# Attention block: the transposed sums leave their PSUM bank through ScalarE, VectorE inverts them from SBUF, GpSimd forms the product

## The chip, the cores and the metric

The kernel runs on one core of a Trainium2 chip. The metric is the device time of one execution in microseconds (us). The four compute engines are called here PE (TensorE), ACT (ScalarE), DVE (VectorE) and POOL (GpSimd); SP is the engine that issues most transfers. Each takes its instructions strictly in program order, and waits on semaphores where the program says so.

## The reference

For x of 8 sequences (b) of 512 positions and 128 features:

```python
xn = _layernorm(x)
qkv = xn @ w_qkv;  Q, K = apply_rope(Q), apply_rope(K)      # 16 heads of 8
attn = softmax(where(causal, Q @ K.T * scale, NEG_INF))
s = (attn @ V) @ w_proj + b_proj
g = silu(ffn(xn))                                           # gated, 384 hidden
out = x + s * g
```

## The kernel before

A first stage (the first third of the time) makes queries, keys, values and the gate for all sequences. The second stage, attention, runs in steps `step(b, g)`: b is the sequence, g = 0 to 3 a group of four heads. A step runs three groups at once, in an order written out by hand for each engine:

- for group g+2 the row maxima: PE makes score blocks in five `max_tile`s into two double banks `m_ps` (L853, L857), DVE reduces each (`row_max`, L730 to L735: tile 0 to 4). `max_tile` t waits until the reduction of tile t-2 has emptied its bank. POOL then splits the maxima in three bf16 parts (`shift_parts`: L391, L393, L395, L397), PE transposes these ("shift", L886), ACT copies them out (L532) and a transfer puts them beside the queries.
- for group g the scores again, in ten `exp_tile`s (exp0 to exp9, PE L834), each in one of three `bank`s; ACT takes the exponential of each into `PT` (L556); POOL zeroes the masked triangles of `PT` in four passes (L423), after exp3, exp7, exp7 and exp9.
- for group g-1 `values` (PE L875) multiplies `PT` with the values into the bank `o_ps`, in four pieces. The values carry a column of ones, so each head's sum comes out beside its eight results.

Once for every two groups ACT copies `o_ps` to `OS` (`copy_o`, L539), and in the next odd step PE transposes that copy into one of the three banks ("sums", L895). DVE's `normalise` reads that bank twice: the reciprocal of the sums (L706), then the product of results and reciprocals (L709), half of the tile `AN` (which is `xnT` in the rows). In the step g = 2 PE transposes the whole `AN` back ("back", L902), ACT copies it (L562) and PE projects it (L910); DVE adds the bias (`projected`, L717), and POOL's `finish` multiplies with the gate and adds x (L433, L436) at the end of step g = 3. POOL also sets up the values of the next half (`Vb`, L415, two copies at the start of each even step).

The three banks go round by a list of items (`ITEMS`): an item may be written when the item three places earlier is emptied. After "sums" come exp5, exp6 and exp7, so exp7 takes the bank of "sums"; after "shift" (which stands between exp2 and exp3) PE's stream goes on with exp3. PE stands still when "shift" has to wait.

Of the kernel before, what the change touches and what calls it, by code (L numbers as in the profile page):

```python
# [6 lines left out]
H, DH = 16, 8  # L7
HID = 384
P = 128
TB = S // P  # L10
# [22 lines left out]
def wait(eng, sem, value):  # L33

    if isinstance(value, int) and value <= 0:
        return
    eng.wait_ge(sem, value)
# [10 lines left out]
def exists(b, g):  # L48

    return not isinstance(b, int) or 0 <= NG * b + g < GROUPS  # L50


def attn_ffn_block(nc, x, w_qkv, w_proj, b_proj, w_gate, w_up, w_down,
# [4 lines left out]
    ALU = mybir.AluOpType  # L58
    ACT = mybir.ActivationFunctionType
# [7 lines left out]
    with ctx:  # L67
        def sb(name, shape, dt=fp32):
            return ctx.enter_context(nc.sbuf_tensor(name, shape, dt))

        def sem(name):
            return ctx.enter_context(nc.semaphore(name))
# [31 lines left out]
        msp, mT = sb("msp", [P, P], bf16), sb("mT", [3 * GH * TB, 2, P], bf16)  # L104
        rl = sb("rl", [P, TB, 8])

        OS, AT, AN = ropc[:, 0, :], ropc[:, 1, :], xnT[:, :].rearrange("p (t d) -> p t d", t=TB)
        sS, fo = (rops[:, i, :].rearrange("p (t d) -> p t d", t=TB) for i in range(2))

# [32 lines left out]
            sem("shift_chain"), sem("msp_ready"), sem("mt_done"), sem("mt_copied"))  # L142
        tr_done, rl_ready, norm_ready, ant_done, at_copied = (
            sem("tr_done"), sem("rl_ready"), sem("norm_ready"), sem("ant_done"), sem("at_copied"))
        proj_done, s_ready, sg_ready, f_ready, out_written = (
            sem("proj_done"), sem("s_ready"), sem("sg_ready"), sem("f_ready"), sem("out_written"))

# [48 lines left out]
        def at(kind, g, k=0):  # L196

            return bank[PLACE[(kind, g, k)] % RING]
# [11 lines left out]
        def emptied(b, item):  # L210

            kind, g, k = item
            if kind == "exp":
                return exp_done, b * (TILES * NG) + TILES * g + k + 1
            if kind == "shift":
                return mt_copied, b * NG + g + 2
            if kind == "sums":
                return norm_ready, (b * 2 if g == 1 else b * 2 + 1)
            if kind == "back":
                return at_copied, b  # L220
            return s_ready, b
# [119 lines left out]
        def _(pool):  # L341
# [63 lines left out]
            def step(b, g):  # L405
                if g % 2 == 0 and exists(b, g):
                    half = g // 2

                    wait(pool, pv_done, b * (4 * NG) + 4 * (g - 2))
                    wait(pool, v_stored, B)  # L410
                    wait(pool, pool_prep, PREPARED)
                    for gl in range(2):
                        src = v_all[:, bass.ds(b * TB, TB), :].rearrange(
                            "p t (f c a d) -> p t f c a d", f=2, c=GH, a=2)[:, :, half, :, gl, :]
                        nc.gpsimd.tensor_copy(Vb[:, :, half, :, gl, 16 * gl:16 * gl + DH], src).then_inc(vb_ready, 1)  # L415
                for j, after in ((0, 4), (3, 8), (1, 8), (2, 10)):

                    if j == 2 and exists(b, g + 2):
                        shift_parts(b, g + 2)
                    if exists(b, g):  # L420
                        wait_apart(pool, exp_done, b * (TILES * NG) + TILES * g + after, pool_prep, PREPARED)
                        blk = PT[:, g % 2, :, KEY_COL[j]:KEY_COL[j] + P]
                        nc.gpsimd.affine_select(out=blk, in_=blk, compare_op=ALU.is_ge, fill=0.0, base=0,  # L423
                                                pattern=[[0, GH], [1, P]],
                                                channel_multiplier=-1).then_inc(masked, 1)
                if g == 3 and (not isinstance(b, int) or 1 <= b < B):
                    finish(b - 1)

            def finish(b):
                wait(pool, s_ready, b + 1)  # L430
                pool.wait_ge(g_stored, B)
                wait(pool, out_written, b * 16)
                nc.gpsimd.tensor_tensor(sS[:, :, :], sS[:, :, :], gate_all[:, bass.ds(b * TB, TB), :],  # L433
                                        ALU.mult).then_inc(sg_ready, 1)
                wait(pool, sg_ready, b + 1)
                nc.gpsimd.tensor_tensor(fo[:, :, :], sS[:, :, :], x_all[:, bass.ds(b * TB, TB), :],  # L436
                                        ALU.add).then_inc(f_ready, 1)

            attention_steps(pool, step, tail)


        @block.scalar
        def _(act):
# [83 lines left out]
            def copy_shift(b, g):  # L527

                wait(act, mt_done, b * NG + g + 1)

                wait(act, shift_in[g % 2], b * 64 + 32 * ((g - 2) // 2 + 1))
                nc.scalar.activation(mT[:, g % 2, :], at("shift", (g - 1) % NG)[0:3 * GH * TB, 0:P // 2].bitcast(bf16),  # L532
                                     ACT.Copy).then_inc(mt_copied, 1)


            def copy_o(b, half):
                wait(act, pv_done, b * (4 * NG) + 8 * half + 8)
                wait(act, tr_done, b * 2 + half)
                nc.scalar.activation(OS[:, :], bank[O_BANK][:, :], ACT.Copy).then_inc(o_copied, 1)  # L539

            def step(b, g):
                for k in range(TILES):
                    if exists(b, g):
                        n = b * (TILES * NG) + TILES * g + k
                        wait(act, e_done, n + 1)
                        if k == 0:
                            wait(act, pv_done, b * (4 * NG) + 4 * (g - 1))
                        src = at("exp", g, k)
                        if k < 4:
                            dst = PT[:, g % 2, k, 0:512]  # L550
                        elif k < 8:
                            dst = PT[:, g % 2, k - 4, 512:1024]
                        else:
                            dst = PT[:, g % 2, k - 8:k - 5:2, 1024:1280]
                            src = src.rearrange("p (h q) -> p h q", h=2)
                        nc.scalar.activation(dst, src, ACT.Exp, scale=SCALE).then_inc(exp_done, 1)  # L556
                    if k == 2 and exists(b, g + 1):
                        copy_shift(b, g + 1)
                    if k == 4 and g == 2 and (not isinstance(b, int) or b >= 1):
                        wait(act, ant_done, b)  # L560
                        wait(act, proj_done, b - 1)
                        nc.scalar.activation(AT[:, :], at("back", g), ACT.Copy).then_inc(at_copied, 1)  # L562
                if isinstance(b, int) and b == -1 and g == 3:
                    mid_parts(B - 1)
                if g == 0 and (not isinstance(b, int) or b >= 1):
                    copy_o(b - 1, 1)
                if g == 2 and exists(b, g) and (not isinstance(b, int) or b >= 0):
                    copy_o(b, 0)
# [5 lines left out]
        def _(dve):  # L574
# [123 lines left out]
                rest_of(B - 1)  # L698


            def normalise(b, half):

                wait(dve, norm_ready, b * 2 + half)
                wait(dve, tr_done, b * 2 + half + 1)
                v = at("sums", 3 if half == 0 else 1).rearrange("p (t e w) -> p t e w", t=TB, w=2 * DH)
                nc.vector.reciprocal(rl[:, :, :], v[:, :, :, DH]).then_inc(rl_ready, 1)  # L706
                wait(dve, rl_ready, b * 2 + half + 1)
                wait(dve, ant_done, b)
                nc.vector.tensor_tensor(AN[:, :, 64 * half:64 * half + 64].rearrange("p t (e d) -> p t e d", d=DH),  # L709
                                        v[:, :, :, 0:DH],  # L710
                                        rl[:, :, :].rearrange("p t (e o) -> p t e o", o=1).broadcast_to([P, TB, 8, DH]),
                                        ALU.mult).then_inc(norm_ready, 1)

            def projected(b):
                wait(dve, proj_done, b + 1)
# [23 lines left out]
            def step(b, g):  # L739
                later = not isinstance(b, int)  # L740
                for t in range(M_TILES):
                    if exists(b, g + 2):
                        row_max(b, g + 2, t)
                    if t == 2 and g == 1 and (later or b >= 1):
                        normalise(b - 1, 1)
                    if t == 2 and g == 3 and exists(b, g):
                        normalise(b, 0)
                    if t == 4 and g == 2 and (later or b >= 1):
                        projected(b - 1)

# [251 lines left out]
```

## Time and profile before

| | us |
|---|---|
| time, median of 3 runs | 357.92 (357.7 to 358.85) |
| the profiled execution's own time | 357.83 |
| its span, first to last instruction | 356.1 |
| busy: PE, DVE, ACT, POOL | 319.6, 277.6, 250.1, 155.8 |

The span is what the trace shows of the execution; 1.73 us lie around it. Busy time is the sum of an engine's instructions. PE's matmuls overlap and their ends are modelled, so its share says little; when one group of matmuls begins after another says more.

### The profile page before, as it was taken

How to read it: one execution, taken by the hardware profiler on the slowest of the kernel's cores; microseconds unless marked ns; L12 is line 12 of the kernel's file. 1: busy time of each engine (PE TensorE's matmuls, PEld its weight loads, DVE VectorE, ACT ScalarE, POOL GpSimd, SP SyncE). 2: the span in 40 equal slices, each digit the busy share in tenths (PEclk: the TensorE clock that was granted, in tenths of full speed). 3: DMA queues.
4: the chain of work that ended last, by engine and by line, in shares of the span. 5: the costliest groups of instructions: out<-in, count | busy, mean ns of one | idle time of the engine just before them, and what ended most of it. 6: DMA issues, size and time to landing. Idle time of an engine off the chain costs nothing.

```text
span 356.1 us, 11016 instructions
## 1 busy us (share of the span) xinstructions
PE 319.6 (90%) x3529; PEld 168.1 (47%) x3529; DVE 277.6 (78%) x396; ACT 250.1 (70%) x479; POOL 155.8 (44%) x326
## 2 busy tenths in 40 slices
PE   0699999999976669999999999999999999999882
PEld 0465566665652324444444545544543543544332
DVE  3797565675689739999999999999899899899112
ACT  1576664665632638898788888897887887888950
POOL 5000333203334414554484485385475465556550
PEclk9999999999995559999999999999999999999995
DMA  7900368665446721221231141132113113211002
GB/s 206 239 0 2 98 177 204 168 165 142 119 128 172 182 87 49 82 59 48 64 106 50 50 115 52 46 89 76 46 60 97 54 47 85 80 46 34 3 0 61
DMA packets 33951, 31.94 MB, mean 90 GB/s; under 512 B 5462, under 2 KB 27398, under 8 KB 33926
## 3 DMA queue, kind: packets, MB, share of 16 engines
q1 hardware_dynamic: 33174, 30.73, 32.0%
q10 hardware_dynamic: 752, 0.89, 0.9%
q8 instruction: 14, 0.23, 0.3%
q14 instruction: 11, 0.09, 0.1%
HBM read 16.53 MB, written 14.68 MB: 88 GB/s over the span
## 4 chain that ended last, share of the span: by engine, by line
PE 61%; DVE 10%; issue 9%; POOL 7%; SPq 5%; ACT 3%; DMA 3%; POOLq 1%; DVEq 1%
PE o_ps L875 14%; PE bank L834 9%; PE m_ps L857 7%; PE bank L781 5%; PE m_ps L853 4%; PE m_ps L794 3%; PE m_ps L797 3%; DVE rmax L730 3%; SPq L289 3%; POOL PT L423 3%; PE bank L910 2%; DMA PT<-in_w_down 2%; ACT PT L556 2%; PE bank L808 2%; PE m_ps L803 2%
## 5 line engine op out<-in xcount | busy, mean ns | idle before, releaser
L556 ACT ACTIVATE PT<-bank 128x512 f32<-128x512 f32 x320 | 169.9, 599 | 33.8 <-PE bank L834 32.1
L423 POOL TENSOR_SCALAR_AFFINE_SELECT PT<-PT 128x512 f32<-128x512 f32 x128 | 79.6, 637 | 87.3 <-ACT PT L556 87.3
L834 PE MATMUL bank<-QA,KA 51*128 51x384 bf16 (+3 forms) x512 | 101.7, 306 | 2.8 <-DMA QA<-mT 0.9
L875 PE MATMUL o_ps<-PT,Vb 128*32 128x512 f32 (+3 forms) x1024 | 89.3, 445 | 0.2 <-POOL PT L423 0.2
L857 PE MATMUL m_ps<-KA,QA 48*128 48x384 bf16 (+3 forms) x512 | 81.7, 311 | 0.0
L730 DVE TENSOR_REDUCE rmax<-m_ps 128x2 f32<-128x1024 f32 x64 | 75.5, 1220 | 6.4 <-PE m_ps L857 6.2
L853 PE MATMUL m_ps<-fall,pick 64*128 64x128 bf16 (+1 forms) x640 | 60.5, 214 | 9.2 <-DMA KA<-scratch 5.2
L732 DVE TENSOR_REDUCE rmax<-m_ps 128x2 f32<-128x768 f32 x64 | 61.1, 955 | 9.2 <-PE m_ps L857 7.8
L370 POOL TENSOR_TENSOR parts<-rest,parts 128x1024 f32 (+1 forms) x8 | 21.2, 2650 | 81.6 <-ACT parts L490 81.6
L834 PEld LDWEIGHTS bank<-QA,KA 51*128 51x128 bf16 x512 | 37.0, 95 | 41.3 <-ACT PT L556 13.7
L853 PEld LDWEIGHTS m_ps<-fall,pick 64*128 64x128 bf16 x640 | 31.0, 96 | 35.7 <-issue 17.3
L735 DVE TENSOR_REDUCE rmax<-m_ps 128x4 f32<-128x1024 f32 x32 | 39.0, 1219 | 1.2 <-PE m_ps L857 1.1
L857 PEld LDWEIGHTS m_ps<-KA,QA 48*128 48x128 bf16 x512 | 36.5, 98 | 0.0
L875 PEld LDWEIGHTS o_ps<-PT,Vb 128*32 128x32 f32 x1024 | 22.4, 108 | 26.4 <-issue 18.4
L640 DVE TENSOR_TENSOR PT<-m_ps,PT 128x512 f32<-128x512 f32 x16 | 11.1, 692 | 21.4 <-PE m_ps L797 16.5
L733 DVE TENSOR_REDUCE rmax<-m_ps 128x2 f32<-128x256 f32 x64 | 26.7, 416 | 0.0
L781 PE MATMUL bank<-wdT,PT 128*128 128x128 f32 x192 | 22.9, 276 | 0.1
L781 PEld LDWEIGHTS bank<-wdT,PT 128*128 128x128 f32 x192 | 22.1, 192 | 0.5 <-DVE PT L640 0.4
L532 ACT ACTIVATE mT<-bank 48x128 bf16<-48x128 bf16 x32 | 8.7, 272 | 16.0 <-PE bank L886 15.5
L794 PE MATMUL m_ps<-xnT,wgT 128*128 128x512 f32 x32 | 16.5, 598 | 1.0 <-ACT xnT L470 0.7
L717 DVE TENSOR_TENSOR rops<-bank,bias 128x512 f32<-128x512 f32 x8 | 5.5, 692 | 14.4 <-PE bank L910 14.4
L797 PE MATMUL m_ps<-xnT,wuT 128*128 128x512 f32 x32 | 16.3, 592 | 0.0
(88 smaller groups left out, 355.0 us busy)
## 6 DMA issues: line engine op xcount, KB each, us to landing
QA<-scratch SPq DMA_DIRECT2D x64, 96.0 KB, 2.4
KA<-scratch SPq DMA_DIRECT2D x64, 96.0 KB, 2.4
scratch<-parts SPq DMA_DIRECT2D x8, 384.0 KB, 3.8
scratch<-parts SPq DMA_DIRECT2D x16, 192.0 KB, 3.7
scratch<-parts SPq DMA_DIRECT2D x24, 128.0 KB, 2.6
x_all<-in_x SPq DMA_DIRECT2D x4, 512.0 KB, 9.0
scratch<-parts SPq DMA_DIRECT2D x8, 256.0 KB, 3.5
out_y<-rops SPq DMA_DIRECT2D x8, 256.0 KB, 2.4
```

The lines of the kernel that those rows point to most:

```text
L423: nc.gpsimd.affine_select(out=blk, in_=blk, compare_op=ALU.is_ge, fill=0.0, base=0, pattern=[[0, GH], [1, P]], channel_multiplier=-1).then ...
L556: nc.scalar.activation(dst, src, ACT.Exp, scale=SCALE).then_inc(exp_done, 1)
L730: last = nc.vector.tensor_reduce(top[:, :, t, 3], src[:, :, :], AX.X, ALU.max)
L732: nc.vector.tensor_reduce(top[:, :, t - 2, 2], src[:, :, 0:384], AX.X, ALU.max)
L735: last = nc.vector.tensor_reduce(top[:, :, :, 1], src[:, :, :].rearrange("p r (h k) -> p r h k", h=2), AX.X, ALU.max)
L781: last = nc.tensor.matmul(bank[1][:, u * P:(u + 1) * P], hT[:, c, u * P:(u + 1) * P], wdT[:, c, :], start=(c == 0), stop=(c == HC - 1))
L794: nc.tensor.matmul(gate_at[c], wgT[:, c, :], xnT[:, :], start=True, stop=True).then_inc(gate_done, 1)
L797: nc.tensor.matmul(up_at[c], wuT[:, c, :], xnT[:, :], start=True, stop=True).then_inc(up_done, 1)
L834: last = nc.tensor.matmul(at("exp", g, k)[:, col:col + S - P * j], KA[at_row:at_row + rows, g, h // 2, P * j:P * (j + 1)], QA[at_row:at_ro ...
L853: nc.tensor.matmul(out, pick[rows, f, :], fall[rows, 0:out.shape[1], :], start=(f == 0), stop=False, skip_group_check=True)
L857: last = nc.tensor.matmul(dst[:, r, col:col + P * (i + 1)], QA[HALF * r:HALF * r + ROWS, slot, h, P * i:P * (i + 1)], KA[HALF * r:HALF * r ...
L875: last = nc.tensor.matmul(bank[O_BANK][32 * c:32 * c + 32, P * j:S], Vb[:, j, half, c, gl, :], PT[:, gg % 2, c, KEY_COL[j]:KEY_COL[j] + S ...
```

## The change

The bank of "sums" is copied whole (128x512) to a new SBUF tile `TR` by ACT, right after exp4 of the steps g = 1 and g = 3. That copy, no longer DVE's product, releases the bank. DVE computes the reciprocal from `TR`, now after the reduction of tile 3 and not of tile 2. POOL forms the product from `TR` and the reciprocals, after its last mask of the step, ahead of `finish`.

```diff
             if kind == "sums":
-                return norm_ready, (b * 2 if g == 1 else b * 2 + 1)
+                return sums_out, (b * 2 if g == 1 else b * 2 + 1)
...
+                if g == 1 and (not isinstance(b, int) or b >= 1):
+                    normalise(b - 1, 1)
+                if g == 3 and exists(b, g):
+                    normalise(b, 0)
                 if g == 3 and (not isinstance(b, int) or 1 <= b < B):
                     finish(b - 1)
+
+            def normalise(b, half):
+                wait(pool, rl_ready, b * 2 + half + 1)
+                wait(pool, ant_done, b)
+                nc.gpsimd.tensor_tensor(AN[:, :, 64 * half:64 * half + 64].rearrange("p t (e d) -> p t e d", d=DH),
+                                        TR[:, :, :, 0:DH],
+                                        rl[:, :, :].rearrange("p t (e o) -> p t e o", o=1).broadcast_to([P, TB, 8, DH]),
+                                        ALU.mult).then_inc(norm_ready, 1)
...
+            def copy_sums(b, half):
+                wait(act, tr_done, b * 2 + half + 1)
+                wait(act, norm_ready, b * 2 + half)
+                nc.scalar.activation(TR[:, :, :, :].rearrange("p t e w -> p (t e w)"), at("sums", 3 if half == 0 else 1),
+                                     ACT.Copy).then_inc(sums_out, 1)
...
-            def normalise(b, half):
-
+            def invert_sums(b, half):
+                wait(dve, sums_out, b * 2 + half + 1)
                 wait(dve, norm_ready, b * 2 + half)
-                wait(dve, tr_done, b * 2 + half + 1)
-                v = at("sums", 3 if half == 0 else 1).rearrange("p (t e w) -> p t e w", t=TB, w=2 * DH)
-                nc.vector.reciprocal(rl[:, :, :], v[:, :, :, DH]).then_inc(rl_ready, 1)
-                wait(dve, rl_ready, b * 2 + half + 1)
-                wait(dve, ant_done, b)
-                nc.vector.tensor_tensor(AN[:, :, 64 * half:64 * half + 64].rearrange("p t (e d) -> p t e d", d=DH),
-                                        v[:, :, :, 0:DH],
-                                        rl[:, :, :].rearrange("p t (e o) -> p t e o", o=1).broadcast_to([P, TB, 8, DH]),
-                                        ALU.mult).then_inc(norm_ready, 1)
+                nc.vector.reciprocal(rl[:, :, :], TR[:, :, :, DH]).then_inc(rl_ready, 1)
...
-                    if t == 2 and g == 1 and (later or b >= 1):
-                        normalise(b - 1, 1)
-                    if t == 2 and g == 3 and exists(b, g):
-                        normalise(b, 0)
+                    if t == 3 and g == 1 and (later or b >= 1):
+                        invert_sums(b - 1, 1)
+                    if t == 3 and g == 3 and exists(b, g):
+                        invert_sums(b, 0)
```

How this stands in each engine's stream is shown at three places. First POOL before, the end of a step g = 3 (the four parts of the maxima, the last mask, `finish`):

```order
L391 CAST msp<-rmax 128x2x8
L393 TENSOR_TENSOR rmid<-rmax,msp 128x16
L395 CAST msp<-rmid 128x2x8
L397 TENSOR_TENSOR msp<-rmid,msp 128x2x8
L423 AFFINE_SELECT PT<-PT 128x4x128
L433 TENSOR_TENSOR rops<-rops,gate_all 128x512
L436 TENSOR_TENSOR rops<-rops,x_all 128x512
```

The same place of the changed kernel (its lines have other numbers):

```order
L394 CAST msp<-rmax 128x2x8
L396 TENSOR_TENSOR rmid<-rmax,msp 128x16
L398 CAST msp<-rmid 128x2x8
L400 TENSOR_TENSOR msp<-rmid,msp 128x2x8
L426 AFFINE_SELECT PT<-PT 128x4x128
L439 TENSOR_TENSOR xnT<-TR,rl 128x4x64
L448 TENSOR_TENSOR rops<-rops,gate_all 128x512
L451 TENSOR_TENSOR rops<-rops,x_all 128x512
```

The product (L439) stands between the step's last mask and `finish`; in a step g = 1 it stands between the last mask and the two copies of `Vb`.

DVE before, in a step g = 1 or 3 (tiles 2, 3, 4; a tile 2 or 3 is a pair of reductions):

```order
L732 TENSOR_REDUCE rmax<-m_ps 128x2
L733 TENSOR_REDUCE rmax<-m_ps 128x2
L706 RECIPROCAL rl<-bank 128x32
L709 TENSOR_TENSOR xnT<-bank,rl 128x4x64
L732 TENSOR_REDUCE rmax<-m_ps 128x2
L733 TENSOR_REDUCE rmax<-m_ps 128x2
L735 TENSOR_REDUCE rmax<-m_ps 128x4
```

And after:

```order
L749 TENSOR_REDUCE rmax<-m_ps 128x2
L750 TENSOR_REDUCE rmax<-m_ps 128x2
L749 TENSOR_REDUCE rmax<-m_ps 128x2
L750 TENSOR_REDUCE rmax<-m_ps 128x2
L729 RECIPROCAL rl<-TR 128x32
L752 TENSOR_REDUCE rmax<-m_ps 128x4
```

The product is gone, and the reciprocal has moved one pair later.

ACT after, in a step g = 1 or 3 (copy of the shifts, exp3 and exp4, the new copy, exp5 to exp7, exp8 and exp9):

```order
L547 ACTIVATE mT<-bank 48x128
L577 ACTIVATE PT<-bank 128x512 x2
L554 ACTIVATE TR<-bank 128x512
L577 ACTIVATE PT<-bank 128x512 x3
L577 ACTIVATE PT<-bank 128x2x256 x2
```

Before, the five exponentials exp3 to exp7 stood in one row, with nothing between. PE's stream is unchanged.

## Rows read from the trace of the kernel before

**Rows 1.** Busy time per engine in one sequence's four steps (start:end us, length, then engines).

```profile
227.43:255.28 27.85, 27.30 (x392) 13.35 (x388) 25.93 (x35) 23.40 (x48) 16.41 (x38) 1.00 0.23 68
```

**Rows 2.** POOL in order of time (start, us, line, operation), steps 3 to 1.

```profile
231.77 1.23 POOL L423 TENSOR_SCALAR_AFFINE_SELECT PT<-PT 128x512 f32<-128x512 f32 x2 [2.19 <-ACT PT L556]
...
234.84 1.28 POOL L433 TENSOR_TENSOR rops<-rops,gate_all 128x512 f32<-128x512 f32 x1
...
237.50 0.53 POOL L415 COPY Vb<-v_all 128x128 f32 x2
237.98 1.81 POOL L423 TENSOR_SCALAR_AFFINE_SELECT PT<-PT 128x512 f32<-128x512 f32 x3
...
240.79 0.22 POOL L397 TENSOR_TENSOR msp<-rmid,msp 128x16 bf16<-128x16 f32 x1
```

**Rows 3.** PE in order of time, step g = 1: first `values` piece, then "shift".

```profile
239.61 1.06 PE L875 MATMUL o_ps<-PT,Vb 128*32 128x512 f32 x8
241.14 0.23 PE L886 MATMUL bank<-idh,msp 128*32 128x128 bf16 x2 [0.47 <-POOL msp L397]
```

**Rows 4.** PE in order of time: `values` piece and exp7, steps g = 3, 1, 2.

```profile
229.70 0.85 PE L875 MATMUL o_ps<-PT,Vb 128*32 128x384 f32 x8
230.62 0.33 PE L834 MATMUL bank<-QA,KA 51*128 51x384 bf16 x1
...
243.27 0.85 PE L875 MATMUL o_ps<-PT,Vb 128*32 128x384 f32 x8
244.14 0.33 PE L834 MATMUL bank<-QA,KA 51*128 51x384 bf16 x1
...
250.08 0.85 PE L875 MATMUL o_ps<-PT,Vb 128*32 128x384 f32 x8
250.87 0.33 PE L834 MATMUL bank<-QA,KA 51*128 51x384 bf16 x1
```

**Rows 5.** POOL at the end of step g = 1: last mask, first `Vb` copies.

```profile
247.75 0.64 POOL L423 TENSOR_SCALAR_AFFINE_SELECT PT<-PT 128x512 f32<-128x512 f32 x1
248.34 0.53 POOL L415 COPY Vb<-v_all 128x128 f32 x2
```

**Rows 6.** PE in order of time: "back" of step g = 2.

```profile
248.84 0.66 PE L902 MATMUL bank<-idf,xnT 128*128 128x128 f32 x4
```

**Rows 7.** ACT in order of time: step g = 3 (first two), step g = 2 (last three).

```profile
229.46 1.09 ACT L556 ACTIVATE PT<-bank 128x512 f32<-128x512 f32 x2 [0.16 <-PE bank L834]
231.04 1.57 ACT L556 ACTIVATE PT<-bank 128x512 f32<-128x512 f32 x3 [0.49 <-PE bank L834]
...
249.53 0.60 ACT L562 ACTIVATE ropc<-bank 128x512 f32<-128x512 f32 x1
250.02 1.08 ACT L556 ACTIVATE PT<-bank 128x512 f32<-128x512 f32 x2
251.29 1.58 ACT L556 ACTIVATE PT<-bank 128x512 f32<-128x512 f32 x3 [0.19 <-PE bank L834]
```

**Rows 8.** DVE in order of time, step g = 3.

```profile
230.14 0.42 DVE L709 TENSOR_TENSOR xnT<-bank,rl 128x256 f32<-128x256 f32 x1
230.48 0.95 DVE L732 TENSOR_REDUCE rmax<-m_ps 128x2 f32<-128x768 f32 x1
```

**Rows 9.** Groups of POOL instructions by shape (count, busy us, mean ns).

```profile
L433 POOL TENSOR_TENSOR rops<-rops,gate_all 128x512 f32<-128x512 f32 x7 | 8.9, 1273 | 0.0
...
L393 POOL TENSOR_TENSOR rmid<-rmax,msp 128x16 f32<-128x16 f32 x32 | 7.0, 219 | 4.8 <-POOL msp L391 1.8
```

**Rows 10.** The last half, PE and DVE in order of time.

```profile
346.02 0.66 PE L895 MATMUL bank<-idf,ropc 128*128 128x128 f32 x4 [0.72 <-ACT ropc L539]
...
346.78 0.36 DVE L706 RECIPROCAL rl<-bank 128x32 f32<-128x32 f32 x1 [6.18 <-PE bank L895]
347.17 0.42 DVE L709 TENSOR_TENSOR xnT<-bank,rl 128x256 f32<-128x256 f32 x1
...
347.74 0.63 PE L902 MATMUL bank<-idf,xnT 128*128 128x128 f32 x4 [1.07 <-DVE xnT L709]
```

More of the change, by code:

```diff
@@ L105, in attn_ffn_block @@
         rl = sb("rl", [P, TB, 8])
+        TR = sb("TR", [P, TB, 8, 2 * DH])
         OS, AT, AN = ropc[:, 0, :], ropc[:, 1, :], xnT[:, :].rearrange("p (t d) -> p t d", t=TB)
@@ L144, in attn_ffn_block @@
             sem("tr_done"), sem("rl_ready"), sem("norm_ready"), sem("ant_done"), sem("at_copied"))
+        sums_out = sem("sums_out")
         proj_done, s_ready, sg_ready, f_ready, out_written = (
@@ L558, in step @@
                         copy_shift(b, g + 1)
+                    if k == 4 and g == 1 and (not isinstance(b, int) or b >= 1):
+                        copy_sums(b - 1, 1)
+                    if k == 4 and g == 3 and exists(b, g):
+                        copy_sums(b, 0)
                     if k == 4 and g == 2 and (not isinstance(b, int) or b >= 1):
```

## Prediction

> **What bounds the kernel now.** I cut one sequence's four steps out of the attention stage first, by the stretches of busy time: 27.85 us, of which DVE is busy 25.93, ACT 23.40 and POOL 16.41 [rows 1]. By these shares DVE is the scarce engine and POOL, at 59%, has room, and a change that moves 0.4 us from DVE to POOL looks free. The next views tell it otherwise. The streams of PE, ACT and POOL in order of time show who waits in which step.
>
> In the steps g = 3, 0 and 1 POOL is not 59% busy but full. It starts the two masks that need exp7 at 231.77, and from there mask, parts of the maxima, last mask, `finish`, `Vb` copies, three masks and the next parts follow each other until 240.79 + 0.22 = 241.01, with none but the small gaps of dependent instructions between [rows 2]. At 241.14, 0.13 us after the last of these, PE starts "shift" of step g = 1, and the wait named there is POOL's L397 [rows 3]. PE has nothing else to do meanwhile: its last work was the `values` piece of eight matmuls at 239.61 [rows 3], and what stands behind "shift" in its stream are exp3 and the next `max_tile`. So a stretch of about 9.4 us in every sequence is POOL's alone, and its length goes into the time one for one. Elsewhere PE's own stream sets the pace, with small waits. One of these is for the bank that this change sets free: from the start of the `values` piece to exp7 PE takes 250.87 - 250.08 = 0.79 us in step 2, where exp7's bank is long free, but 230.62 - 229.70 = 0.92 in step 3 and 244.14 - 243.27 = 0.87 in step 1, where it waits for DVE's product [rows 4].
>
> **The change, part by part.**
>
> *The bank freed by ACT.* There is a model for it in the trace: in step 2 ACT already does just this, exp3 and exp4, a copy of a 128x512 bank transposed by PE (0.60 us), then exp5 to exp7, and exp7 follows PE with no more than ACT's usual lag [rows 7]. In step 3 ACT has two gaps of 0.16 and 0.49 us ahead of exp5 and exp7, together 0.65; the copy costs one place in its stream, 250.02 - 249.53 = 0.49 us [rows 7]. It fits, at no cost. If that cover were gone, each of the 15 copies ahead of the last would cost up to 0.49. The gain is the wait removed: exp7 comes 0.13 us sooner in step 3 (I count 7 of these, b = 0 to 6) and 0.08 in step 1 (7 more): 0.9 + 0.6 = 1.5 us.
>
> *DVE's product gone.* It takes DVE's next reduction 230.48 - 230.14 = 0.34 us later [rows 8], and the reduction of tile 4 and all behind it comes that much sooner. But "shift" of the next step does not: it needs the parts of the maxima, which stand behind POOL's masks, which wait for exp7 [rows 2]. That path gains exp7's 0.13 us, already counted, and nothing more. So I book DVE's 0.34 us at zero; what hides it is POOL's chain. The reciprocal itself stays, from SBUF instead of PSUM; I take its length as unchanged. Moved behind tile 3 it delays no reader of the bank, as ACT's copy has freed that.
>
> *POOL's product, how long?* No such row exists: 256 elements a partition, two operands, one of them repeated eightfold. Nearest from below, half a row each way in size: POOL's products and differences of 16 elements take 219 ns, those of 512 take 1273 [rows 9]. A line through both gives 219 + 240 × (1273 - 219)/496 = 729 ns. The copies of `Vb`, in the same short runs of eight, take 0.53 us for two times 128 elements [rows 2]; with one operand that is a lower bound. The upper bound is the 512-element row itself, 1.27 us, if the short runs and the stride cost a factor near two. I take 0.73, since the 4-dimensional `Vb` copies show no penalty for short runs, and keep 0.53 and 1.27.
>
> [...]
>
> *The product in step 3.* It stands ahead of `finish`, inside the full stretch of [rows 2]. All behind it comes 0.73 us later, "shift" of the next step 1 and PE with it [rows 3]. That holds where `finish` runs, and a step 1 with its own "shift" follows: b = 1 to 6, so 6 × 0.73 = 4.4 us. For b = 0 there is no `finish` (237.50 - 234.84 = 2.7 us of room [rows 2]), for b = 7 nobody waits. What queues behind on POOL is in time for its other readers: the mask that `values` needs ends at about 238.62 (237.98 + 0.64) and would end at 239.35 less the 0.13 above, while PE takes that piece up at 239.61, or 0.13 sooner [rows 2, 3].
>
> *The product in step 1.* Here "back" of step 2 waits for it. Before, AN was complete ahead of exp7 of step 1, at 244.14 [rows 4]. Now POOL starts the product where it started the `Vb` copies, at 248.34 [rows 5]; it ends at 249.07, and with the 0.13 us from POOL to PE seen in [rows 2, 3] "back" may start at 249.20, where it started at 248.84 [rows 6]: 0.36 us late. The path to the product (exp7, masks, parts) and the path to "back" shift together, so this holds after the other terms too. exp5 and all of PE's stream stand behind "back", and PE goes on without a pause into projection and next step, so nothing gives it back. 7 times (b = 1 to 7): 2.5 us.
>
> *The last half.* Here all is in series: transposes end at 346.68, reciprocal, product, "back" at 347.74, that is 1.06 us [rows 10]. After: 0.05 + ACT's copy 0.60 + 0.06 + reciprocal 0.36 + 0.13 + product 0.73 + 0.13 = 2.06. Cost 1.0 us.
>
> Sum: 4.4 + 2.5 + 1.0 - 1.5 = +6.4 us. On the profiled execution's own 357.83 us that makes 364.2; it is 0.09 below the median of the runs, less than their spread, so I leave it at 364.2. In the product's length D the sum moves by 6 + 7 + 1 = 14 times D: with 0.53 it is 361.4, with 1.27 it is 371.8.
>
> **The rivals.**
>
> A. *DVE is the bound, and its relief is what counts (faster).* DVE's reduction of tile 4 ends 0.34 us sooner, and PE's `max_tile` 1 of the next step, which waits for it, with it. If POOL's product found room, the kernel would gain the 1.5 us and at most 14 × 0.34 = 4.8 us, and lose the tail's 1.0: between 357.3 and 352.5, I say 355. For it speaks 25.93 of 27.85 us busy [rows 1]. Against it: POOL's stream has no room at the place where the product stands. The point from which it decides: my sum is 14 D - 2.3 - 1.5, where 2.3 is the room that "back" leaves (7 × 0.37) less the rest of the tail (0.27), and it falls below zero for D under 0.27 us. A copy of 128 elements already takes as long [rows 2]. Chance 0.07.
>
> B. *The product hides in POOL's free 41%.* Then only exp7's gain and the tail count: 357.83 - 1.5 + 1.0 = 357.3, no difference. This needs "shift" of step 1 to have another releaser than [rows 3] says. Chance 0.05.
>
> C. *The product is slow.* Above 0.95 us. At 1.5 times my value, 1.09 us, it is 14 × 0.36 = 5.0 more, 369.3; at the upper bound 371.8. It speaks for it that inputs and output come in runs of eight elements with jumps between. PE then also waits longer, and the mask for `values` gets late, by less than "shift" does. Chance 0.20. The Trainium skill's GPSIMD Engine Reference (section Performance pitfalls for Q7 kernels) puts half more per element on reads of a step over 8 bytes; inside a run of eight the step is 4 bytes, and the rule would reach only the jumps.
>
> D. *ACT's copy is not hidden.* Then exp5 to exp7 come late in 15 steps by up to 0.49 us, 7.4 us above the sum less the 1.5 gained: up to 373. Against it stands the same sequence in step 2 [rows 7]. Chance 0.05.
>
> **How the numbers follow.** The forecast, products of 0.6 to 0.95 us on POOL's full stretch, has 0.63 of the chance. A has 0.07, B 0.05, C 0.20, D 0.05. Predicted is the forecast's sum, 364.2. From 360.5 to 371 the range takes in the lower bound of D, a little of the DVE gain that I booked at zero, and all of C but the end; that leaves out A, B, half of D and the edges, about 0.2. A measurement of this kernel tells changes above 0.3%, 1.1 us. Faster than that is A, 0.07; within it B and 0.01 from the forecast's lower edge, 0.06; slower the rest, 0.87.
>
> **What the profile after would show.** A new POOL row of 16 products, mean near 730 ns. "shift" of step 1 waits for POOL longer: 0.73 us more of PE's idle time in each of b = 2 to 7. "back" waits for POOL, not for nobody. From the `values` piece to exp7 0.79 us in all steps. A sequence takes 27.85 + 0.73 + 0.36 - 0.21 = 28.7 us. ACT busy 9.6 us more, with no new waits behind it. DVE busy about 6.8 us less and idle more. The prediction is wrong if the sequence's length stays at 27.9 or less, or if the product row is not between 0.6 and 0.95 us.

## The result and the profile after

The changed kernel takes 362.39 us (median of 4 runs, 360.93 to 364.76) beside 358.19 us for the kernel before: a ratio of 1.0123, 95% interval 1.0065 to 1.018. Run again beside the experiments it took 360.68 us beside 357.61, a ratio of 1.0081 (1.0053 to 1.0109). The profiled execution took 360.93 us with a span of 359.2, 3.1 us more than the span before. It is slower, as forecast, by two thirds or half of the 6.4 us forecast.

The three groups of new or moved operations, from the groups by line (shape, count, busy us, mean ns, idle before):

```profile
L439 POOL TENSOR_TENSOR xnT<-TR,rl 128x256 f32<-128x256 f32 x16 | 10.1, 630 | 0.3 <-DVE rl L729 0.3
L554 ACT ACTIVATE TR<-bank 128x512 f32<-128x512 f32 x16 | 9.6, 601 | 0.7 <-PE bank L912 0.7
L729 DVE RECIPROCAL rl<-TR 128x32 f32<-128x32 f32 x16 | 5.5, 345 | 9.7 <-ACT TR L554 9.7
```

POOL's product takes 630 ns, not 730; copy and reciprocal have the lengths assumed. The best measure of a step is the distance from one "shift" transpose to the next. One sequence before (steps 3, 0, 1, 2 and the next 3; the third row is that of [rows 3] and is left out), PE in order of time:

```profile
227.63 0.23 PE L886 MATMUL bank<-idh,msp 128*32 128x128 bf16 x2
234.43 0.23 PE L886 MATMUL bank<-idh,msp 128*32 128x128 bf16 x2
...
247.94 0.23 PE L886 MATMUL bank<-idh,msp 128*32 128x128 bf16 x2
255.49 0.23 PE L886 MATMUL bank<-idh,msp 128*32 128x128 bf16 x2
```

and after, with "back" (L919) of step 2 among them:

```profile
228.47 0.23 PE L903 MATMUL bank<-idh,msp 128*32 128x128 bf16 x2
235.03 0.23 PE L903 MATMUL bank<-idh,msp 128*32 128x128 bf16 x2
242.35 0.23 PE L903 MATMUL bank<-idh,msp 128*32 128x128 bf16 x2 [1.05 <-POOL msp L400]
248.97 0.23 PE L903 MATMUL bank<-idh,msp 128*32 128x128 bf16 x2
250.09 0.66 PE L919 MATMUL bank<-idf,xnT 128*128 128x128 f32 x4 [0.16 <-POOL xnT L439]
256.73 0.23 PE L903 MATMUL bank<-idh,msp 128*32 128x128 bf16 x2
```

| us from "shift" to "shift", steps | 3 to 0 | 0 to 1 | 1 to 2 | 2 to 3 | sum |
|---|---|---|---|---|---|
| before | 6.80 | 6.71 | 6.80 | 7.55 | 27.86 |
| after | 6.56 | 7.32 | 6.62 | 7.76 | 28.26 |
| difference | -0.24 | +0.61 | -0.18 | +0.21 | +0.40 |

So two steps became shorter and two longer. The longer ones have the releasers that were forecast: POOL's parts in step 1 and POOL's product at "back". POOL after, in order of time, from the masks of step 3 to the parts that "shift" of step 1 waits for (to be read beside [rows 2]), and the end of step 1 (beside [rows 5]):

```profile
232.47 1.23 POOL L426 TENSOR_SCALAR_AFFINE_SELECT PT<-PT 128x512 f32<-128x512 f32 x2 [2.05 <-ACT PT L577]
233.64 0.20 POOL L394 CAST msp<-rmax 128x16 bf16<-128x16 f32 x1
...
235.46 0.63 POOL L439 TENSOR_TENSOR xnT<-TR,rl 128x256 f32<-128x256 f32 x1
236.04 1.28 POOL L448 TENSOR_TENSOR rops<-rops,gate_all 128x512 f32<-128x512 f32 x1
...
242.00 0.22 POOL L400 TENSOR_TENSOR msp<-rmid,msp 128x16 bf16<-128x16 f32 x1
...
248.79 0.64 POOL L426 TENSOR_SCALAR_AFFINE_SELECT PT<-PT 128x512 f32<-128x512 f32 x1
249.40 0.63 POOL L439 TENSOR_TENSOR xnT<-TR,rl 128x256 f32<-128x256 f32 x1
```

From the masks to the end of the parts POOL is full for 242.22 - 232.47 = 9.75 us, 0.51 more than the 9.24 of [rows 2]: the product's place is 0.58 long (236.04 - 235.46), and the parts of step 3 start 0.08 closer behind the masks, of which more below. The product of step 1 ends at 250.03, and "back" starts 0.06 us later.

The last half (beside [rows 10]):

```profile
348.57 0.66 PE L912 MATMUL bank<-idf,ropc 128*128 128x128 f32 x4 [0.72 <-ACT ropc L560]
351.01 0.66 PE L919 MATMUL bank<-idf,xnT 128*128 128x128 f32 x4 [1.78 <-POOL xnT L439]
```

1.78 us between the two where it was 1.07: 0.7 more.

### The profile page after: what moved, and what is told of

It is laid out like the page before. It is cut to its first block, busy times and chain, and to the rows that moved or that the text cites. A ratio compares the mean times of both kernels' runs of the same rounds, so it can differ in the third digit from the quotient of the medians.

```text
span 359.2 us, 11067 instructions
## 1 busy us (share of the span) xinstructions
PE 319.5 (89%) x3529; PEld 169.0 (47%) x3529; DVE 272.2 (76%) x380; ACT 256.8 (72%) x495; POOL 164.2 (46%) x342
## 4 chain that ended last, share of the span: by engine, by line
PE 68%; POOL 11%; issue 6%; SPq 5%; ACT 4%; DMA 3%; POOLq 2%; DVE 1%; ACTq 0%
PE o_ps L892 15%; PE bank L851 9%; PE m_ps L874 8%; PE bank L798 5%; PE m_ps L811 4%; POOL PT L426 4%; PE m_ps L814 4%; PE m_ps L870 4%; ACT PT L577 3%; SPq L292 3%; PE bank L912 2%; PE bank L927 2%; PE bank L811 2%; PE bank L825 2%; PE m_ps L820 2%
## 5 line engine op out<-in xcount | busy, mean ns | idle before, releaser
L851 PEld LDWEIGHTS bank<-QA,KA 51*128 51x128 bf16 x512 | 38.0, 95 | 38.9 <-ACT PT L577 14.5
L811 PE MATMUL m_ps<-xnT,wgT 128*128 128x512 f32 x32 | 17.4, 627 | 0.7 <-ACT xnT L485 0.7
L903 PEld LDWEIGHTS bank<-idh,msp 128*32 128x32 bf16 x64 | 3.3, 96 | 30.4 <-ACT PT L577 19.2
L814 PE MATMUL m_ps<-xnT,wuT 128*128 128x512 f32 x32 | 17.2, 621 | 0.0
```

The lines of the kernel that those rows point to most:

```text
L811: nc.tensor.matmul(gate_at[c], wgT[:, c, :], xnT[:, :], start=True, stop=True).then_inc(gate_done, 1)
L814: nc.tensor.matmul(up_at[c], wuT[:, c, :], xnT[:, :], start=True, stop=True).then_inc(up_done, 1)
L851: last = nc.tensor.matmul(at("exp", g, k)[:, col:col + S - P * j], KA[at_row:at_row + rows, g, h // 2, P * j:P * (j + 1)], QA[at_row:at_ro ...
```

## The experiments

All were timed in five rounds beside the kernel before. "Sequence" is the distance from "shift" of a step 3 to the next, from the profile, in the later part of the attention stage (from the sequence of 227 us on), where it repeats within 0.04 us (27.85 before).

| kernel | median us | ratio to before, 95% interval | sequence us |
|---|---|---|---|
| changed kernel again | 360.68 | 1.0081 (1.0053 to 1.0109) | 28.27 |
| product on DVE | 359.29 | 1.0021 (0.9989 to 1.0054) | 27.95 |
| POOL's product twice | 373.39 | 1.0441 (1.0405 to 1.0477) | 29.43 |
| DVE loaded as before | 364.90 | 1.0193 (1.0157 to 1.0228) | 28.77 |
| both products in POOL's gap | 356.82 | 0.9950 (0.9919 to 0.9981) | 27.47 |
| step 3's product in the gap | 358.18 | 1.0012 (0.9972 to 1.0053) | 27.69 |
| in the gap, last half as before | 355.83 | 0.9924 (0.9888 to 0.9960) | 27.48 |
| product behind `finish` | 361.54 | 1.0080 (1.0048 to 1.0112) | 28.20 |

The first four ran together (before: 357.61), the last four too (before: 358.05).

**The changed kernel again.** No edit.

> The changed kernel as it is, timed again beside the others. Its profile had 28.26 us per sequence (from one shift transpose to the same one a sequence later), 0.42 more than before, and a span 3.1 us longer, while its median lay 4.2 us above. If the trace tells it all, the median should settle near 361.0 to 361.5 and the sequence at 28.26; if something outside this one profile counts (a spread of its own in the runs), the median stays near 362.4 with the same sequence.

360.68 us, 3.07 above the kernel before, and the sequence at 28.27: the trace tells it all. The median of the first four runs had a spread of its own on top, a part of whose source is shown further down.

**The product on DVE.**

```diff
-                nc.gpsimd.tensor_tensor(AN[...], TR[...], rl[...], ALU.mult).then_inc(norm_ready, 1)
...
                 nc.vector.reciprocal(rl[:, :, :], TR[:, :, :, DH]).then_inc(rl_ready, 1)
+                wait(dve, rl_ready, b * 2 + half + 1)
+                wait(dve, ant_done, b)
+                nc.vector.tensor_tensor(AN[...], TR[...], rl[...], ALU.mult).then_inc(norm_ready, 1)
```

> ACT's copy and the freed bank stay, the reciprocal stays behind tile 3, but the product goes back to DVE (from SBUF). Theory (POOL's product is the cost, the freed bank a gain): POOL's stretch is as before, exp7 comes 0.13 and 0.08 us sooner, so 27.63 us per sequence, and with ACT's copy 0.6 us more in the last half some 357.0 in all. Rival (ACT's copy in line with the exponentials is the cost): at least 28.0 per sequence and 360 or more.

27.95 us and 359.29: between the two, and neither is right. The steps 0 to 1 and 2 to 3 are as before (6.68 and 7.54), so POOL's product did cause the long ones. But the steps 3 to 0 and 1 to 2 take 6.85 and 6.90, a little more than before, although the bank is free early. The freed bank alone (with ACT's copy and the later place of the reciprocal, which this kernel keeps) gains nothing. POOL and DVE of this kernel, in order of time, at the end of a step 3:

```profile
231.88 1.25 POOL L426 TENSOR_SCALAR_AFFINE_SELECT PT<-PT 128x512 f32<-128x512 f32 x2 [2.06 <-ACT PT L565]
233.32 0.20 POOL L394 CAST msp<-rmax 128x16 bf16<-128x16 f32 x1 [0.19 <-DVE rmax L746]
```

```profile
231.97 1.22 DVE L746 TENSOR_REDUCE rmax<-m_ps 128x4 f32<-128x1024 f32 x1
```

The masks are over at 233.13, and POOL still waits, until 0.13 us after DVE's reduction of tile 4 (233.19). That reduction, not the masks, lets the parts begin. PE waits for the same reduction, as it empties the double bank that `max_tile` 1 of the next step needs. PE of this kernel, in order of time, and the sum of this wait over the whole profile (total us, times, longest):

```profile
233.25 0.23 PE L864 MATMUL m_ps<-fall,pick 64*128 64x64 bf16 x4 [0.19 <-DVE rmax L746]
```

```profile
PE m_ps L864 <- DVE rmax L746: 2.8, 14, 0.4
```

Fourteen times is once in each step 3 and step 1; the kernel before shows this wait as idle time of PE only once. From "shift" of step 3 to the end of tile 4 it is 5.31 us here (233.19 - 227.88) and 5.27 before (232.90 - 227.63): DVE, with hardly any idle time in between, is no faster for the freed bank. Why these steps are even 0.05 and 0.10 longer than before stays open.

**DVE loaded as before.** The changed kernel, with a second product on DVE that nobody reads; ACT's next copy waits for it too.

```diff
                 nc.vector.reciprocal(rl[:, :, :], TR[:, :, :, DH]).then_inc(rl_ready, 1)
+                wait(dve, rl_ready, b * 2 + half + 1)
+                wait(dve, junk, b * 2 + half)
+                nc.vector.tensor_tensor(JK[:, :, :, :], TR[...], rl[...], ALU.mult).then_inc(junk, 1)
```

> The changed kernel with an added product on DVE, behind the reciprocal, into a tile that nobody reads: DVE has its old load back, all else stays. Theory (DVE's relief starts the parts of the maxima about 0.1 us sooner in the steps 3 and 1): 28.26 + 0.2 = 28.45 us per sequence, 1.4 us in all. Rival (the prediction's booking, the relief is worth nothing): 28.26, and no change.

The direction of the theory, and more than twice its size: 28.77 us, 0.50 more per sequence than the changed kernel, 0.28 in each of the steps 3 to 0 and 1 to 2 (6.84 and 6.90 against 6.56 and 6.62), and 4.2 us in all, which is 14 × 0.28 = 3.9 and little else. POOL and DVE again, same place:

```profile
265.18 1.25 POOL L427 TENSOR_SCALAR_AFFINE_SELECT PT<-PT 128x512 f32<-128x512 f32 x2 [2.06 <-ACT PT L579]
266.63 0.20 POOL L395 CAST msp<-rmax 128x16 bf16<-128x16 f32 x1 [0.19 <-DVE rmax L759]
```

```profile
264.93 0.42 DVE L734 TENSOR_TENSOR JK<-TR,rl 128x256 f32<-128x256 f32 x1
265.27 1.22 DVE L759 TENSOR_REDUCE rmax<-m_ps 128x4 f32<-128x1024 f32 x1
```

The wait is the same 0.19 for tile 4. With DVE's load back, all of the gain of these steps is gone, the 0.13 us of exp7 included.

**POOL's product twice.** The first goes into a tile that nobody reads.

```diff
                 wait(pool, ant_done, b)
+                wait(pool, junk, b * 2 + half)
+                nc.gpsimd.tensor_tensor(JK[:, :, :, :], TR[...], rl[...], ALU.mult).then_inc(junk, 1)
                 nc.gpsimd.tensor_tensor(AN[...], TR[...], rl[...], ALU.mult).then_inc(norm_ready, 1)
```

> The changed kernel with POOL's product done twice, the first into a tile that nobody reads. Theory (the product lies on the path in step 3 and in step 1): each sequence grows by two pitches of about 0.59 us, from 28.26 to 29.45, and the whole by 6 + 7 + 1 = 14 times 0.6, 8.4 us, to about 370. Rival (only the stretch of steps 3, 0, 1 is full, the step before back has room): one pitch, 28.85, and 4.2 us in all. Rival (POOL has room): nothing.

29.43, as the theory has it to 0.02: POOL's product lies on the path in both steps, at its full length each time. In all it costs 12.7 us more than the changed kernel, 4 more than expected. Between the first and the last "shift" the two profiles differ by 7.3 us (7.2 expected); behind the last one by 3.0, where 1.2 was due. Another 1.3 us lie ahead of the first, where the edit changes nothing, and the medians are 1.0 us further apart than the two profiles. Stretches of the last sequence (start:end, length, busy of PE, PEld, DVE, ACT, POOL, granted clock, transfers' share, GB/s):

```profile
342.00:344.00 2.00, 0.62 (x6) 0.28 (x7) 0.00 (x0) 1.55 (x4) 2.00 (x5) 0.96 0.00 0
344.00:346.00 2.00, 2.00 (x12) 0.98 (x16) 0.00 (x0) 0.92 (x2) 0.94 (x3) 0.50 0.03 6
346.00:348.00 2.00, 2.00 (x26) 0.66 (x22) 0.00 (x0) 1.20 (x3) 0.00 (x0) 0.69 0.03 8
```

PE is idle for 1.4 of 2 us, waiting for POOL, and then runs at half the clock (0.50, the level of 1.2 GHz) for some three microseconds. In this profile a late POOL is paid twice there; that the clock makes up all of the 1.8 us too many is not shown.

**Both products in POOL's gap.** The same operations in other places: the product ahead of POOL's second mask and no longer behind its last one, the reciprocal behind tile 2.

```diff
+                    if j == 3 and g == 1 and (not isinstance(b, int) or b >= 1):
+                        normalise(b - 1, 1)
+                    if j == 3 and g == 3 and exists(b, g):
+                        normalise(b, 0)
                     if j == 2 and exists(b, g + 2):
                         shift_parts(b, g + 2)
...
-                    if t == 3 and g == 1 and (later or b >= 1):
+                    if t == 2 and g == 1 and (later or b >= 1):
                         invert_sums(b - 1, 1)
-                    if t == 3 and g == 3 and exists(b, g):
+                    if t == 2 and g == 3 and exists(b, g):
                         invert_sums(b, 0)
```

> The changed kernel with the same operations, but POOL's product stands ahead of its second mask, where POOL waits about 2 us for exp7, and DVE's reciprocal is back behind tile 2 so that it is ready by then. Theory (the product costs because of where it stands, and the two reliefs together are worth 0.2 us in the steps 3 and 1): step 1's shift comes about 6.7 after step 0's (7.3 now), step 2 back to 7.5, some 27.4 us per sequence, 0.4 below the kernel before; in all 355 us, some 5.5 below the changed kernel, 2.5 below the one before. Rival (POOL's load as such is the cost, or DVE stalls on ACT's copy): 27.8 or more, no gain over the kernel before.

27.47 us, and 0.5% below the kernel before (interval 0.2 to 0.8); by the two ratios to that kernel it is 1.3% below the changed one. The median, 356.82, is 1.8 us above the 355 expected. POOL in order of time:

```profile
228.85 0.63 POOL L430 TENSOR_SCALAR_AFFINE_SELECT PT<-PT 128x512 f32<-128x512 f32 x1 [1.76 <-ACT PT L577]
230.17 0.63 POOL L439 TENSOR_TENSOR xnT<-TR,rl 128x256 f32<-128x256 f32 x1 [0.69 <-DVE rl L729]
231.54 1.22 POOL L430 TENSOR_SCALAR_AFFINE_SELECT PT<-PT 128x512 f32<-128x512 f32 x2 [0.75 <-ACT PT L577]
232.71 0.20 POOL L394 CAST msp<-rmax 128x16 bf16<-128x16 f32 x1
```

The product has 0.69 us of waiting ahead of it and 0.75 behind it. The same load on POOL, on ACT and on DVE, 0.8 us less per sequence: the cost was one of place.

**Step 3's product in the gap.** Only the half of that edit that belongs to step 3.

> The same for step 3 alone; step 1 keeps product and reciprocal where the change put them. Theory: the 0.6 us of the full stretch go, the 0.2 us of the late back stay: 27.65 us per sequence, 6 times 0.6 = 3.6 us less than the changed kernel, about 357. Rival (the late back is the larger cost): 28.0 or more, 359.

27.69 us, 0.58 less than the changed kernel, the whole of the stretch's share and no more; step 2 to 3 keeps its 7.76. The rival is out. The spans differ by 359.2 - 355.9 = 3.3 us, close to the 3.6 expected; the ratio to before, 1.0012, is no difference that this measurement tells, and the median lies 1.2 us above the 357 expected.

**The product behind `finish`.**

```diff
-                if g == 3 and exists(b, g):
-                    normalise(b, 0)
                 if g == 3 and (not isinstance(b, int) or 1 <= b < B):
                     finish(b - 1)
+                if g == 3 and exists(b, g):
+                    normalise(b, 0)
```

> The changed kernel with step 3's product behind the two operations that finish the sequence before, not ahead of them. Theory (only the length of POOL's full stretch counts, not the order in it): 28.26 us per sequence and the time of the changed kernel, 360.7. Rival (it was the late finish that cost): 27.7 us per sequence and 3.6 us less.

28.20 us and the same ratio as the changed kernel's, 1.0080. The order inside the full stretch is worth 0.07 us per sequence; its length counts.

**In the gap, and the last half as before.** Only for the last sequence's second half DVE inverts and multiplies from the PSUM bank (the old code); ACT's copy and POOL's product are left out there.

```diff
-                    if k == 4 and g == 1 and (not isinstance(b, int) or b >= 1):
+                    if k == 4 and g == 1 and (not isinstance(b, int) or 1 <= b < B):
                         copy_sums(b - 1, 1)
...
-                        invert_sums(b - 1, 1)
+                        (last_half if isinstance(b, int) and b == B else invert_sums)(b - 1, 1)
```

> As the kernel with both products in POOL's gap, and the last half, where all is in series, goes the old way: DVE inverts and multiplies from the PSUM bank, without ACT's copy. Theory: the same 27.4 us per sequence and 0.7 us less at the end, 354.4 in all, about 1% below the kernel before. Rival: the end costs nothing of its own, no difference to the kernel it is made from.

355.83 us, 0.76% (0.40 to 1.12) below the kernel before: the lowest median of all, and 1.4 us above the 354.4 expected. The wait ahead of the last "back" is 1.14 us here:

```profile
344.96 0.66 PE L926 MATMUL bank<-idf,ropc 128*128 128x128 f32 x4 [0.72 <-ACT ropc L562]
346.76 0.63 PE L933 MATMUL bank<-idf,xnT 128*128 128x128 f32 x4 [1.14 <-DVE xnT L740]
```

against 1.78 with ACT's copy and POOL's product, so 0.64 of the 0.7 us are there in the trace. The 1 us between this median and that of both products in the gap lies within the intervals and does not show it by itself. Nor does the span: behind "back" the last projection (L941 here, L927 in the changed kernel) takes 1.08 us in this profile, at a granted clock of 1.00, and 1.77 in the changed kernel's, which falls to 0.50 in it.

**Where a part of the runs' spread comes from.** The attention stage begins with PE at half the clock, and when the full one is granted differs from profile to profile. The kernel before and the one with the product behind `finish`, same stretches:

```profile
132.00:134.00 2.00, 1.96 (x25) 1.03 (x21) 1.03 (x2) 1.65 (x4) 0.64 (x1) 0.69 0.01 3
134.00:136.00 2.00, 2.00 (x35) 1.13 (x38) 1.93 (x4) 1.50 (x4) 0.08 (x1) 1.00 0.05 11
```

```profile
136.00:138.00 2.00, 2.00 (x21) 1.01 (x14) 0.70 (x2) 0.62 (x2) 0.00 (x0) 0.50 0.00 0
138.00:140.00 2.00, 2.00 (x28) 0.86 (x26) 1.23 (x1) 1.11 (x3) 1.62 (x4) 0.70 0.15 46
```

In the first the clock is full from 134 us on, in the second after 138. The latter's profiled execution took 364.90 us where the median is 361.54; the first two "shifts" after 130 us are 8.94 us apart in it, and 6.97 and 7.19 in the kernel before and the changed one, where the clock came back near 134. The mean granted clock of whole runs points the same way: of the 35 runs of the kernel before timed with the last four kernels, the four above 360 us have 0.945 or 0.946, the other 31 have 0.950 to 0.964. It is not the whole: the fastest kernel's profile has the full clock only after 137 us, and its 355.98 us is at the median. So totals of single executions differ by more than the change is worth, while the sequences of the traces repeat to hundredths.

## Why the prediction was right, and where it failed

The direction was right, and so was the mechanism of the three costs: POOL's full stretch, "back" and the last half. The account of the gains was not. The forecast of 364.2 lies 1.8 us above the measured median; against the later comparison (3.07 us of loss, 6.4 forecast) it is 3.3 too high; that the first median came nearer to the forecast is the luck of four runs. The three costs were booked too high and the gains together too low. Between the two gains one error hid a part of another: 1.5 us were booked for the freed bank, which gains nothing alone, and nothing for DVE's relief, without which there is no gain. Its steps against the trace:

| step | predicted | measured | from |
|---|---|---|---|
| product in step 3, six times | +4.4 | 6 × 0.60 = +3.6 | steps 0 to 1, 0.61; doubled, 0.60 |
| late "back", seven times | +2.5 | 7 × 0.21 = +1.5 | steps 2 to 3 |
| last half | +1.0 | +0.7 | 1.78 against 1.07 |
| bank freed, exp7 sooner | -1.5 | 0 by itself | product on DVE |
| DVE relieved | 0 | with the former, 7 × (0.24 + 0.18) = -2.9 | steps 3 to 0, 1 to 2 |
| sum | +6.4 | +2.9 (span: +3.1) | |

The measured terms are read in one sequence. In the other ones the longer steps 2 to 3 differ by 0.21 to 0.25, and by 0.37 in the first that has "back"; steps 3 to 0 by 0.22 to 0.30.

**The term that was mis-sized: the product's length.** 630 ns against 729, interpolated between 16 and 512 elements. (Whether the repeated operand or the size puts it under that line, no run separates.) With 0.10 less in 14 places that is 1.4 us of the 3.5 too many. The range from 0.53 to 1.27 held it, and rival C, the slow product, is out: runs of eight elements cost nothing that shows beside that line. POOL's handing over to PE took 0.06 us at "back", not 0.13, which is another 0.5 us over seven times.

**The step that failed: "that path gains exp7's 0.13 us ... and nothing more".** The prediction said that the parts of the maxima wait for the masks, so for exp7, and booked DVE's relief at zero. They wait for both the masks and DVE's reduction of tile 4, and in the kernel before it was the latter that came last. Before, DVE's tile 4, and POOL and PE with what it releases:

```profile
231.68 1.22 DVE L735 TENSOR_REDUCE rmax<-m_ps 128x4 f32<-128x1024 f32 x1
```

```profile
233.02 0.20 POOL L391 CAST msp<-rmax 128x16 bf16<-128x16 f32 x1
```

```profile
232.95 0.23 PE L853 MATMUL m_ps<-fall,pick 64*128 64x64 bf16 x4
```

From the first of the two masks to the parts POOL needs 1.17 us, as the changed kernel shows (233.64 - 232.47); the kernel before took 1.25 between the same two, because tile 4 ended at 232.90 and the parts began 0.12 us later, at 233.02. PE's `max_tile` 1 of the next step, which rival A names, started 0.05 us after the end of tile 4, and "shift" followed 1.48 later (234.43 - 232.95); with the product on DVE it is again 1.48 (234.73 - 233.25). In the changed kernel DVE holds neither of them:

```profile
232.10 1.21 DVE L752 TENSOR_REDUCE rmax<-m_ps 128x4 f32<-128x1024 f32 x1
```

```profile
233.49 0.22 PE L870 MATMUL m_ps<-fall,pick 64*128 64x64 bf16 x4
```

Tile 4 ends at 233.31, `max_tile` 1 starts 0.18 later, and "shift" (235.03) comes 0.13 after POOL's parts (234.90), 1.54 after `max_tile` 1. So two paths lead from tile 4 to "shift", by the parts and by PE's own stream. Before the change "shift" came 0.14 us after the parts, hardly later than the 0.13 where POOL decides; which of the two paths decided there, the traces do not tell. What they show is that the reduction stood ahead of both. DVE's relief is also larger than the 0.34 us that the prediction read for it: the reciprocal holds DVE for 0.26 us now (232.10 - 231.84), where it took 0.38 with the product waiting for it (230.14 - 229.76 before).

With only exp7 sooner these steps do not shorten (6.85); with DVE's load put back on the changed kernel they lengthen by 0.28; with both, as changed, they are 0.24 and 0.18 shorter than before. DVE's relief without the freed bank was not tried; the masks would let the parts begin 0.08 us sooner (1.25 less 1.17), so that is about what it would be worth per step, but this is argued, not shown.

**The rivals.** A (DVE's relief decides) was half right and was dismissed too fast: in the steps 3 to 0 and 1 to 2 DVE did stand on the path, the relief is real, as much as 0.28 us a step once exp7 does not hold it up, and with the product out of the way (both in the gap) the kernel does end below the one before, by 0.5%, where 0.8% was booked for it. B (hidden in POOL's free 41%) is refuted where the change put the product, by the doubled one; but POOL's free time exists 2 us further up, and there the product does hide. D (ACT's copy not hidden, up to 0.49 us a step) is out for the changed kernel: the copy stands in the steps 3 to 0 and 1 to 2, and these became shorter. The exponentials follow it in ACT's stream without idle time, and from the `values` piece to exp7 PE takes 0.78 or 0.79 us in every step, as forecast:

```profile
230.02 0.60 ACT L554 ACTIVATE TR<-bank 128x512 f32<-128x512 f32 x1
230.50 2.82 ACT L577 ACTIVATE PT<-bank 128x512 f32<-128x512 f32 x5
```

With the product on DVE the same steps are 0.05 and 0.10 longer than before; a part of that may be the copy's.

What the profile was to show came in part: the row of 16 products at 630, not 730; "back" waiting for POOL; PE's wait for POOL's parts at 1.05 us, where 0.47 stood before, 0.58 more and not 0.73; the sequence at 28.26, not 28.7; DVE busy 5.4 us less (272.2) and ACT 6.7 more (256.8), not 6.8 and 9.6. These two were reckoned with an instruction's length where its place in the stream counts: neighbours overlap, so DVE's product fills 0.34 us of its engine and not 0.425 (16 × 0.34 = 5.4), ACT's copy 0.49 and not 0.60 except in the last half, where it stands alone. For ACT that makes 15 × 0.49 + 0.60 = 8.0, so 1.3 us of the difference stay unexplained; and as DVE's reciprocal shrank too, its 5.4 fits by more than this one term.

The Trainium skill's GPSIMD Engine Reference (section Elementwise — side-by-side cycle accounting) puts a two-operand operation at about 2.6 cycles per element on this engine. At the 1.2 GHz with which that section reckons, this is an estimate of 0.55 us for 256 elements, to which the dispatch of an instruction is added; the trace has 0.63. For the 512 elements of `finish` the same estimate is 1.11 us, and the trace has 1.27. The Trainium skill's rule in the same reference (section Performance pitfalls for Q7 kernels), half more for reads with a step over 8 bytes, did not bite inside runs of eight: the product is not above the line through the rows of 16 and 512 elements, but 0.10 us below it.

## What to carry to other kernels

An engine that is busy 59% of the time can be full exactly where an operation is put: look at its stream between the operations that others wait for, and put the new one into a gap whose inputs are ready, here 2 us further up in the same stream (from 0.8% slower to 0.5% faster with the same work). Where an operation waits for two engines, read both arrivals: the gain of the earlier one is nothing until the later one moves too (here exp7 0.13 us sooner gained nothing alone, and 0.24 and 0.18 a step together with DVE's relief), and the reliefs have to be booked together. The sequence's length inside one trace decides a question of 0.1 us that the totals, with their spread, cannot.

## What had not been expected of the hardware

The time at which PE's full clock is granted after the thin first part of the attention stage differs between the profiled executions of these kernels, from about 133 to 139 us; the one with the latest was 3.4 us above its kernel's median (364.90 and 361.54). A wait of PE late in the last sequence, with PE idle for 1.4 of 2 us, was followed by about three microseconds at a granted clock of 0.50 to 0.69. And a product of 256 elements in runs of eight with a repeated operand took 630 ns on POOL within 8 ns (625 to 633), half of the 1273 ns of 512 contiguous elements: shape and repetition cost nothing that shows.
